# One expert's weights behind each causal tile's stores; fillers, a second load queue and another order in the fill

**Profiler page.** The page is one execution under the profiler, slowest core; times in us unless marked ns, Lnnn a source line. Parts: engine busy times, 40 slices in busy tenths (PEclk is TensorE's granted clock), DMA queues, the critical chain, the costliest instruction groups (busy, mean ns, idle before and its releaser), DMA issues.

```text
span 780.9 us, 16575 instructions
## 1 busy us (share of the span) xinstructions
PE 701.9 (90%) x5945; PEld 482.0 (62%) x5946; DVE 418.0 (54%) x910; ACT 272.4 (35%) x573; POOL 350.5 (45%) x593
## 2 busy tenths in 40 slices
PE   2667999999999999977897999998979999999992
PEld 2445666666666666533575777766447777777772
DVE  3356777777777776534673677664522222222220
ACT  1224444444444444421553555654101111111110
POOL 5534666666566543323442444442033344444431
PEclk9968999999999999999996999999999999999997
DMA  7500000000000000003993000000111111111110
GB/s 208 161 8 9 9 8 9 9 16 8 3 2 3 3 1 2 3 1 126 399 269 100 29 29 29 29 15 29 65 34 34 37 47 47 39 50 51 36 37 8
DMA packets 28054, 39.09 MB, mean 50 GB/s; under 512 B 5646, under 2 KB 21135, under 8 KB 27985
## 3 DMA queue, kind: packets, MB, share of 16 engines
q1 hardware_dynamic: 23904, 27.92, 11.7%
q0 software_dynamic: 4080, 10.23, 4.6%
HBM read 31.72 MB, written 7.21 MB: 50 GB/s over the span
## 4 chain that ended last, share of the span: by engine, by line
PE 73%; DVE 6%; SPq 6%; ACT 5%; POOL 4%; issue 3%; DMA 2%; DVEq 0%; POOLq 0%; ACTq 0%
PE PS L613 28%; PE PS L930 14%; PE PS L945 8%; SPq L331 6%; PE PS L607 4%; PE PS L794 4%; POOL v_all L536 3%; PE PS L670 2%; PE PS L738 2%; PE PS L961 2%; PE PS L693 2%; PE PS L817 2%; PE PS L626 2%; PE PS L663 1%; PE PS L761 1%
## 5 line engine op out<-in xcount | busy, mean ns | idle before, releaser
L613 PE MATMUL PS<-W 128*128 128x512 f32 (+3 forms) x712 | 212.2, 442 | 18.8 <-DMA W<-in_L_attn_wvT 11.4
L613 PEld LDWEIGHTS PS<-W 128*128 128x128 f32 x712 | 117.0, 201 | 81.2 <-issue 48.5
L930 PE MATMUL PS<-W,late 128*128 x368 | 116.5, 460 | 1.8 <-DVE late L1571 1.8
L983 ACT ACTIVATE W<-PS 128x256 f32<-128x256 f32 (+3 forms) x162 | 60.3, 383 | 110.2 <-PE PS L607 47.3
L930 PEld LDWEIGHTS PS<-W,late 128*128 128x128 f32 x368 | 68.1, 190 | 32.7 <-issue 2.2
L424 POOL TENSOR_SCALAR rs<-mv 128x1 f32<-128x1 f32 x80 | 18.4, 229 | 92.6 <-DVE mv L1202 91.2
L566 POOL DMA_INDIRECT out<-v_all,si x23 | 23.4, 1018 | 81.2 <-DVE v_all L1548 81.2
L442 POOL TENSOR_TENSOR rs<-rs,neghalf 128x1 f32<-128x1 f32 x96 | 54.7, 569 | 8.0
L530 POOL TENSOR_TENSOR pad<-late 128x256 f32<-128x256 f32 x32 | 22.6, 729 | 76.5 <-DVE late L1445 76.5
L1563 DVE TENSOR_TENSOR v_all<-PS,v_all 128x704 f32<-128x704 f32 x23 | 20.5, 892 | 57.6 <-PE PS L930 57.6
L613 PE MATMUL PS<-causal 128*128 128x256 f32 (+1 forms) x128 | 48.8, 506 | 0.5 <-ACT causal L983 0.5
(11 more groups left out here) (176 smaller groups left out, 1276.7 us busy)
## 6 DMA issues: line engine op xcount, KB each, us to landing
W<-in_gateT SPq DMA_DIRECT2D x8, 704.0 KB, 13.3
W<-in_upT SPq DMA_DIRECT2D x8, 704.0 KB, 13.7
W<-in_downT SPq DMA_DIRECT2D x8, 448.0 KB, 10.7
W<-in_L_ffn_We SPq DMA_DIRECT2D x8, 256.0 KB, 6.1
W<-in_downT SPq DMA_DIRECT2D x8, 256.0 KB, 11.0
h_rows<-h SPq DMA_DIRECT2D x16, 128.0 KB, 1.8
W<-W SPq DMA_DIRECT2D x64, 2.0 KB
xn_rows<-causal SPq DMA_DIRECT2D x8, 128.0 KB, 1.7
```

The costliest lines, as they stand in the source:

```text
L613: ins = pe.matmul(dst, a, b, start=n == 0, stop=n == len(lhsT) - 1)
L930: ins = pe.matmul(PS[:, 1 + 2 * half + n, 0:IH], xsT[u][:, k, :], w, start=k == 0, stop=k == KD - 1)
L983: act.activation(dst, src, ACT.Copy, **k).then_inc(s[sem], 1)
```

**Timings so far.**

| | before |
|---|---|
| time, median of 3 | 780.55 us |
| profiled execution: its own time / span | 782.59 / 780.9 us |
| TensorE busy | 701.9 us (90%) |
| VectorE, ScalarE, GpSimd busy | 418.0, 272.4, 350.5 us |
| granted TensorE clock, mean | 0.968 |
| TensorE's share of the chain that ended last | 73% |

**Task.**

```python
h = layernorm(word_emb[ids] + pos_emb + type_emb[types]) * gamma + beta
# layer 0, attention: softmax over the query axis, minus the identity
x = layernorm(h); s = (x @ wq) @ (x @ wk).T * 128 ** -0.5
h = h + (softmax(s, axis=1) - eye) @ (x @ softmax(wv, axis=0).T / 256)
# layer 0, ffn: attention over the heads' tokens with latent K/V, then 8 soft-gated experts
x = layernorm(h); r = rmsnorm(x); kv = (r @ Wdown + bdown) @ Wup + bup
x = x + attention(r @ Wq + bq, kv) @ Wo + bo      # per token: 16 heads against 16 heads
g = softmax(rmsnorm(x) @ Wg + bg); h = h + x + sum_e g[e] * (rmsnorm(x) @ We[e])
# layer 1: causal attention with rotary embedding, 16 heads
h = h + causal_attention(rope(layernorm(h) @ [Wq, Wk]), v) @ Wo
# layer 1, ffn: each token goes to one of 8 experts (256 -> 704 -> 256), gated by silu
x = layernorm(h); e = argmax(x @ router)
h = h + (silu(x @ gate[e].T) * (x @ up[e].T)) @ down[e].T
```

**Modification.** Five things: expert 0's weights are loaded when layer 0 is over, and those of experts 1 to 7 one at a time behind the stores of successive causal tiles; three attention weights are issued from ScalarE's queue and the small loads are counted by two semaphores; TensorE runs fillers (products of a zero mask into a bank that is not in use) at the start and in the fill; in the fill the first attention's scores use bank b0 instead of b4, and transposes, scores' maxima, reciprocals and the folded bias come at other places of the order; the last output of the fill is issued within the first tile's step.

```diff
...
-    "p_set masks ident_b prep fold_ps wa wv_mx wv_ex wv_s we_in wf_s "
+    "p_set masks emb_in prep fold_ps wa wv_mx wv_ex wv_s we_in wf_s "
...
         load(ids[:], dr["idsT"], "ids_in")
-        load(typ_i[:], dr["typesT"], "small_in")
-        load(pos_t, dr["L0_tok_pos_emb"], "small_in")
-        load(t01[:, 0, :], dr["L0_tok_type_emb"][0, :].partition_broadcast(P), "small_in")
-        load(t01[:, 1, :], dr["L0_tok_type_emb"][1, :].partition_broadcast(P), "small_in")
+        load(typ_i[:], dr["typesT"], "emb_in")
+        load(pos_t, dr["L0_tok_pos_emb"], "emb_in")
+        load(t01[:, 0, :], dr["L0_tok_type_emb"][0, :].partition_broadcast(P), "emb_in")
+        load(t01[:, 1, :], dr["L0_tok_type_emb"][1, :].partition_broadcast(P), "emb_in")
         load(gam, dr["L0_tok_gamma"].partition_broadcast(P), "small_in")
...
         load(ident[:], dr["ident"], "small_in")
-        load(wqT, rows(dr["L0_attn_wqT"], KD), "w0_in")
-        load(wkT, rows(dr["L0_attn_wkT"], KD), "w0_in")
-        load(w_vs, rows(dr["L0_attn_wvT"], KD), "w0_in")
         load(w_q, rows(dr["L0_ffn_Wq"], KD), "wf_in")
...
         sp.wait_ge(s["c_acc"], B)
-        for e in range(E):
-            load_gate_up(e)
-        for e in range(E - 1):
-            load_down(e)
+        load_gate_up(0)
+        load_down(0)
...
             step_d(i)
+            if 1 <= i - 3 < E:
+                load_gate_up(i - 3)
+            if 1 <= i - 3 < E - 1:
+                load_down(i - 3)
         sp.wait_ge(s["e_lgs"], B)
...
         pool.memset(neghalf[:], -0.5).then_inc(s["p_set"], 1)
+        pool.memset(mask_qk[:], 0.0).then_inc(s["p_set"], 1)
...
             if i == 8:
-                pool.memset(mask_qk[:], 0.0).then_inc(s["p_set"], 1)
                 pool.memset(before[:], 1.0).then_inc(s["p_set"], 1)
...
+        def idle(n, bank):
+            for _ in range(n):
+                pe.matmul(bank, mask_qk[:], mask_qk[:].unsqueeze(1).to_broadcast([P, 4, P]), start=True, stop=True,
+                          skip_group_check=True)
+        pe.wait_ge(s["p_set"], 2)
+        idle(8, b6)
         pe.wait_ge(s["w0_in"], 48)
...
+            def normed_T():
+                pe.wait_ge(s["b_x2"], n + 1)
+                if due(n):
+                    pe.wait_ge(s["b_xT"], n)
+                if due(n - 1):
+                    pe.wait_ge(s["b_nTs"], n - 1)
+                if due(n - 2):
+                    pe.wait_ge(s["c_lb"], n - 2)
+                transpose(b7, x2[n % 2], KD, "b_T")
+            def output(z, bank):
+                pe.wait_ge(s["a_vn"], z + 1)
+                pe.matmul(bank[:, 0:D], ET[z % 2], vn, start=True, stop=True).then_inc(s["a_O"], 1)
+            if i == -2:
+                idle(14, b6)
             if w is not None:
...
                     pe.wait_ge(s["wf_s"], 4)
-                    pe.wait_ge(s["kv_dn"], 2)
                 pe.wait_ge(s["b_xT"], t + 1)
-                pe.wait_ge(s["a_done"], min(t + 2, B))
+                if due(t):
+                    pe.wait_ge(s["a_done"], min(t + 2, B))
                 if due(t - 1):
...
                 ins.then_inc(s["b_qkv"], 1)
+                if t == 0:
+                    output(1, b0)
             if u is not None:
...
                 transpose(b2, xn[z % 2], KD, "a_T")
+            if n is not None and i < 0:
+                normed_T()
+            if i < 0:
+                idle(2, b6)
             if u is not None:
...
             if z is not None:
+                if i < 0:
+                    idle(2, b6)
                 pe.wait_ge(s["a_uT"], z + 1)
...
                     pe.wait_ge(s["a_done"], z)
-                product(b4[:, D:D + P], kt(xTA[z % 2]), kt(uT[z % 2]), "a_S")
-            if n is not None:
-                pe.wait_ge(s["b_x2"], n + 1)
-                if due(n):
-                    pe.wait_ge(s["b_xT"], n)
-                if due(n - 1):
-                    pe.wait_ge(s["b_nTs"], n - 1)
-                if due(n - 2):
-                    pe.wait_ge(s["c_lb"], n - 2)
-                transpose(b7, x2[n % 2], KD, "b_T")
+                product((b4 if i >= 0 else b0)[:, D:D + P], kt(xTA[z % 2]), kt(uT[z % 2]), "a_S")
+            if n is not None and i >= 0:
+                normed_T()
             if u is not None:
...
                     pe.wait_ge(s["b_exp"], 2 * t)
+                else:
+                    pe.wait_ge(s["a_done"], 2)
                 if z is not None:
...
             if z is not None:
-                pe.wait_ge(s["a_vn"], z + 1)
-                pe.matmul(b4[:, 0:D], ET[z % 2], vn, start=True, stop=True).then_inc(s["a_O"], 1)
+                if i == -2:
+                    idle(8, b6)
+                if i != -1:
+                    output(z, b4 if i >= 0 else b0)
             if w is not None:
                 experts(3)
-            if i == -1:
+            if i == -2:
                 pe.wait_ge(s["wf_in"], 16 * 14)
...
-        pe.wait_ge(s["small_in"], 16 * 7)
+        pe.wait_ge(s["small_in"], 16 * 3)
         pe.wait_ge(s["wa"], 2)
-        def idle(n):
-            for _ in range(n):
-                masked(b7, mask_qk)
...
         pe.wait_ge(s["masks"], 8)
-        pe.wait_ge(s["ident_b"], 1)
+        pe.wait_ge(s["prep"], 4)
         pe.wait_ge(s["w1_in"], 16 * 8)
...
+        act.dma_start(wqT, rows(dr["L0_attn_wqT"], KD)).then_inc(s["w0_in"], 16)
+        act.dma_start(wkT, rows(dr["L0_attn_wkT"], KD)).then_inc(s["w0_in"], 16)
+        act.dma_start(w_vs, rows(dr["L0_attn_wvT"], KD)).then_inc(s["w0_in"], 16)
...
+            def normed_T_out():
+                act.wait_ge(s["b_T"], n + 1)
+                if due(n - 1):
+                    act.wait_ge(s["b_qkv"], n - 1)
+                copy(xT[n % 2].rearrange("p k t -> p (k t)"), b7[:, 0:D], "b_xT")
             if w is not None:
...
                 copy(xTA[z % 2].rearrange("p k t -> p (k t)"), b2[:, 0:D], "a_xT")
+            if n is not None and i < 0:
+                normed_T_out()
             if w is not None:
...
                     act.wait_ge(s["a_O"], z - 1)
-                act.activation(ET[z % 2], b4[:, D:D + P], ACT.Exp, bias=m[:, 0:1], scale=SCALE0, accum_out=m[:, 1:2]
+                act.activation(ET[z % 2], (b4 if i >= 0 else b0)[:, D:D + P], ACT.Exp, bias=m[:, 0:1], scale=SCALE0, accum_out=m[:, 1:2]
                                ).then_inc(s["a_E"], 1)
-            if n is not None:
-                act.wait_ge(s["b_T"], n + 1)
-                if due(n - 1):
-                    act.wait_ge(s["b_qkv"], n - 1)
-                copy(xT[n % 2].rearrange("p k t -> p (k t)"), b7[:, 0:D], "b_xT")
+            if n is not None and i >= 0:
+                normed_T_out()
             if u is not None:
...
-        act.wait_ge(s["w0_in"], 48)
         for i in range(-3, B + 1):
...
             count = ready(dve, NORMS[x][1] + t + 1)
-            dve.wait_ge(s["small_in"], 16 * 7)
             dve.wait_ge(s[f"n{n}_st"], count)
...
-        dve.wait_ge(s["small_in"], 16 * 7)
+        dve.wait_ge(s["emb_in"], 16 * 4)
         dve.tensor_copy(typ, typ_i[:]).then_inc(s["prep"], 1)
...
                                   ).then_inc(s["wv_s"], 1)
-            dve.tensor_copy(ident_b[:], ident[:]).then_inc(s["ident_b"], 1)
+            dve.tensor_copy(ident_b[:], ident[:]).then_inc(s["prep"], 1)
...
                                          ALU.mult, ALU.add).then_inc(s["c_y"], 1)
+            def values_ri():
+                dve.wait_ge(s["a_E"], z + 1)
+                if due(z - 1):
+                    dve.wait_ge(s["a_vn"], z - 1)
+                dve.reciprocal(m[:, 2:3], m[:, 1:2]).then_inc(s["a_ri"], 1)
+            def row_maxima():
+                dve.wait_ge(s["b_S"], t + 1)
+                if due(t - 1):
+                    dve.wait_ge(s["b_nT"], t - 1)
+                dve.tensor_reduce(nm0[t % 2].rearrange("p (g j) -> p j g", j=4),
+                                  PS[:, 0:4, :].rearrange("p j (g k) -> p j g k", g=4), AX.X, ALU.max, negate=True
+                                  ).then_inc(s["b_nm"], 1)
...
                 normed(x2[n % 2], h[:, n, :], 3, n % 2, "b_x2")
+            if i == -1:
+                dve.wait_ge(s["wf_in"], 16 * 14)
+                dve.wait_ge(s["fold_ps"], 3)
+                dve.tensor_tensor(b_qkv[:, D:3 * D], b1, b_up, ALU.add).then_inc(s["kv_dn"], 1)
             if y is not None:
...
                 dve.wait_ge(s["a_S"], z + 1)
-                dve.tensor_reduce(m[:, 3:4], b4[:, D:D + P], AX.X, ALU.max, negate=True).then_inc(s["a_mx"], 1)
+                dve.tensor_reduce(m[:, 3:4], (b4 if i >= 0 else b0)[:, D:D + P], AX.X, ALU.max, negate=True).then_inc(s["a_mx"], 1)
                 dve.wait_ge(s["a_mx"], 2 * z + 1)
...
                 dve.tensor_scalar(m[:, 0:1], m[:, 3:4], SCALE0, None, ALU.mult).then_inc(s["a_mx"], 1)
+            if i == 0:
+                row_maxima()
+                values_ri()
             if y is not None:
...
                 rs_ready("a0", y)
```

(40 more changed lines are left out.)

**Predicted.** The prediction took the kernel to be bound by TensorE, busy 90% of the span. Gains of 10.9 + 1.5 + 4 + 1 = 17.4 us would bring 780.55 us to 763 us, 8 times in 10 between 755 and 771.

**Outcome.** Change in run time: -1.5%.

| | before | after |
|---|---|---|
| time, median (range) | 781.22 us (780.38 to 783.27), 4 runs | 769.21 us (766.78 to 771.14), 4 runs |
| ratio to before, 95% interval | | 0.9849 (0.9811 to 0.9886) |
| profiled execution: its own time / span | 782.59 / 780.9 us | 766.78 / 765.1 us |
| TensorE busy | 701.9 us (90%) | 703.8 us (92%) |

The kernel is 12.0 us faster by the medians, a ratio of 0.9849. Places are read from the traces; sizes are taken from the timed runs where there are any.

The account below looks back on a forecast made before the run.

Parts of the forecast that it names:

- The causal term: Causal stage: store waiting behind experts' transfers; 5.7 us lost standing still plus 5.2 us at lower clock, all 10.9 won.
- The start term: Start of the fill: VectorE's first operation waits for seven small loads; four in the group and another weight queue win 1.5 us.
- The filler term: Fill, 30 to 70 us: fillers holding full clock shrink work by about 7 us, counted as 4 us.
- The forecast's way to a slower kernel: 40 fillers cost up to 18 us ahead of real work, causal stage wins nothing: about 791 us; chance of slower 0.03.
- the 6.5 us of the fill: The fill's forecast gains together: 1.5 us at the start, 4 us from fillers, 1 us from reordering.
- The reordering term: Fill: row maxima, reciprocal and bias fold taken off the first tiles' chain, perhaps 1 us.

Follow-up runs that it names:

- the loads alone: Kernel before with only the experts' transfers reordered, one expert behind each causal tile's stores: 772.64 us against 781.26 us, ratio 0.9884.

**Why the forecast was right in its range and its main term, and too large in the fill.**

**The main cause.** The kernel became faster mainly because the stores of normalised rows no longer stand behind the burst of expert transfers. With that order alone changed it took 772.64 us against 781.26 us, 8.6 us (7.1 to 11.0) of the 12.0 us of the whole change; in the traces the causal stage, from the first to the last row maximum of the causal attention (one VectorE operation in each tile), fell from 167.3 us to 157.1 us. Before, SyncE issued 30 transfers of experts ahead of the first store, which so went out at 407.08 us; with the transfers reordered it went at 390.2 us. VectorE could not rewrite the buffer until that store had landed, 9.94 us after its issue; TensorE did 2.28 us of work in 8 us, and then the granted clock was 0.50, the lower of its two levels (1.2 GHz), for 8 us. After the change TensorE is busy 57.01 of the 60 us from 370 to 430 us at a granted clock of 1.00.

**The queue more than the traffic.** When the whole burst stayed and only the stores went to ScalarE's queue, VectorE waited for no store, TensorE was busy 7.94 us in the same 8 us, and the causal stage took 158.6 us (one execution). The Trainium skill (DMA: Bandwidth & Descriptors, section "Queues, rings and completion order") says that the DMA engines take turns between the queues that have work for them, and that a queue's descriptors are taken up in order. This run agrees: on a queue of their own the two stores in the midst of the burst landed after 7.3 and 6.8 us, where the experts' transfers issued from 396 us on took 10.5 us or more, so that the stores overtook some that had been issued before them. Most of what saved the stage is the earlier issue, though: 399.3 us instead of 407.08 us, 7.8 us, against 2.6 us by which the landing took less. The forecast named the store's 9.94 us after its turn at the queue; the longer part of its delay, 17 us, came before that turn.

**The causal term: right.** 5.7 us of standstill and 5.2 us of lower clock, 10.9 us, were forecast; the traces show 10.3 us between the kernel before and after, and 10.2 us with the loads alone. Nothing of it was given back later: from the last causal maximum to the end it is 243.8 and 244.0 us. By the timed runs it is 8.6 us, with an interval of 7.1 to 11.0 us that holds the 10.2 us; the kernel before was profiled in an execution 1.4 us above its median.

**The start term: wrong.** The forecast took 1.5 us from a smaller first group of small loads and from weights on another queue. VectorE did start 0.2 us earlier, but the next operation, GpSimd's first addition, needs the gathered rows, which landed at 10.01 us, where it had started at 9.73 us before; the gathers even took longer, 7.1 us in the median instead of 6.1 us, and did so in all four executions with weights on ScalarE's queue (7.0 to 7.7 us; 6.1 to 6.3 us in the four without). That the weights, which now move at the same time, slow them is likely, but no run separates it. The step that failed is that the last small load was taken for the only thing that the start waits for.

**The filler term: wrong.** 4 us were forecast from a clock held up by fillers. Without all 40 fillers the changed kernel took 767.89 us, against 769.21 and 768.04 us with them: they are worth nothing that can be measured. They do warm the engine: the first eight fillers take 3.59 us and eight later ones 1.89 us, and 12 products behind them take 2.02 us, where cold ones took 4.65 us for 16. The Trainium skill (TensorE: Matmul & The Clock Gate, Part 1) puts it thus: "the default state is throttled, and activity releases the throttle." The filler durations agree with that. But they stand in front of the first tile's transposes, which start at 19.4 instead of 17.1 us, and the clock falls later all the same: as a mean from 30 to 70 us it is 0.80 in both executions of the changed kernel, 0.79 without fillers, 0.74 before, and 0.66 in an execution with all fillers in which only VectorE's maxima stood later. The 1.4 us by which they bring the first row maxima of layer 0's head attention forward have shrunk to 0.2 us at 83 us. The forecast's way to a slower kernel priced them too high: all 40 took 13.6 us, 0.34 us each, not 18 us, since the 0.44 us were the mean of a line with four forms of other products; and its 791 us come out only if the 6.5 us of the fill are counted as won all the same.

**The reordering term: too small.** 1 us was forecast for the whole reordering. With the fillers left out the change still beat the loads alone by 4.8 us (767.89 against 772.64 us, timed side by side; the slowest run of the one, 770.5 us, lies below the fastest of the other, 771.5 us). What is left there beside the loads is the order, since the second queue did not move the start: the first tile's score maximum runs at 22.90 us without fillers and at 22.85 us before. In the traces the first full step's projections start at 36.66 us without fillers, where before they started at 41.06 us. Of these 4.4 us, 0.7 us are there by the second tile's score maximum; 1.4 us come from its reciprocal, which no longer waits behind the next tile's normalising (1.0 instead of 2.4 us after the start of the maximum); and 2.3 us come from what stood ahead of the projections before, an output (0.81 us), the bias fold's two products (2.00 us) and a wait of 0.90 us, less the 1.4 us by which ScalarE's copies ahead of them now take longer. Behind the projections the first head maxima no longer stand 2.4 us behind their scores. What each move gives in the end is open. With VectorE's maxima and reciprocal of the first full step put back behind the next tiles' normalising the kernel took 770.75 us, 1.5 to 2.7 us more than the changed one, and with only the loads and these maxima moved it took 769.47 us, 2.4 us less by the ratios than with the loads alone. Both point to some 2 us for the maxima, but the intervals overlap, and in both profiled executions slower products of the fill hid what the order did.

**The sum.** The forecast's 10.9 + 1.5 + 4 + 1 = 17.4 us met 12.0 us. By the timed runs the loads gave 8.6 us and the fill 3.4 us, for which 6.5 us had been counted: the reordering more than was thought, the fillers and the start nothing. That the time fell inside the forecast's range, 755 to 771 us, is in part luck: had the reordering brought the 1 us that was counted and not 3.4 us, 769.2 us would have been about 771.6 us.

**What to carry to other kernels.**

A small store that someone waits for must not be queued behind a burst of loads that nobody needs yet: put the loads behind it in pieces that fit a step, or give the store a queue of its own. Price a stall with the lower clock behind it, which here was nearly as large as the standstill (5.2 and 5.7 us). Fillers ahead of a short chain paid for themselves here and no more, so time the kernel without them, and judge changes of a few us in a fill by several runs, since in one profiled execution slower or faster products can hide them. When a store is late, look at when it was issued as well as at how long it took to land.

**What was not expected of the hardware.**

- The same instructions of a fill take different times from one execution to the next. The eight projections of the first full step took 1.58 us in both executions of the changed kernel and 2.93 us in one whose program is the same up to there. Single times of the changed kernel run from 765.71 to 771.05 us, but both of these runs had a mean granted clock of 0.972, so the clock is not shown to make this spread. The Trainium skill (TensorE: Matmul & The Clock Gate, Part 1) calls the warm-up run-variable, since what it watches does not start with the kernel; the traces agree in that the durations differ at the same place of the program.
- The granted clock in the profile's first 30 us does not fit the durations. Without fillers it is given as 1.00 from 18 to 24 us, yet the 16 products there took 4.65 us, as long as the same 16 took at 0.50 in another execution (at 46 us), and 2.47 us at 1.00 in the kernel before (at 46 us); the first eight fillers took 449 ns each at a stated 1.00, where later ones took 236 ns.
- Issuing a transfer takes longer while many are under way. SyncE needed 0.39 to 0.73 us for each of the first eight transfers of the burst and 1.8 us as a mean for each of the 22 that followed, which is what held back the store behind them.
- The down matrices move more slowly than the gate and up matrices. In the kernel before the DMA engines carried 379 GB/s at a share of 1.05 from 384 to 396 us, when gate and up ended, and 236 GB/s at a share of 1.12 from 396 to 412 us, with down alone:

```profile
384.00:396.00 12.00, 11.39 (x167) 8.59 (x167) 8.05 (x17) 6.72 (x12) 6.16 (x10) 1.00 1.05 379
396.00:412.00 16.00, 15.72 (x220) 12.13 (x221) 11.08 (x25) 10.51 (x16) 9.15 (x15) 1.00 1.12 236
```

So one expert takes longer than its 2.1 MB at 400 GB/s: 1.4 MB of gate and up at 400 and 0.7 MB of down at 236 GB/s make an estimated 6.5 us instead of 5 us, still well inside a step of 10.5 us.
- With the DMA engines full, compute did not slow: TensorE was busy 15.72 of 16 us at full clock under the burst, and its 256-column products with weights took 380 ns in the median there (384 to 412 us) and 380 ns after the burst (440 to 520 us).
